# Adaptive-norm feed-forward kernel: bias of the modulated tokens moved from TensorE to VectorE, two steps reordered

## Chip, cores and metric

The kernel runs on one core of a Trainium2 chip. The metric is the device time of one execution in microseconds (us). TensorE (PE) multiplies matrices into PSUM; VectorE (DVE), ScalarE (ACT) and GpSimd (POOL) do the elementwise work, and SyncE (SP) issues most transfers. Each engine takes its own instructions in the order in which they are written, and the engines wait for each other by semaphores.

## What is computed

There are 4096 tokens (64 sequences of 64) of 256 channels, and a condition vector of 128 per sequence. Two blocks follow each other, both with a residual. Cut to what matters:

```
# block 0: a linear layer with modulated input, demodulated per sequence
styles = cond @ (affine_w / sqrt(128)).T + affine_b
dcoefs = rsqrt(sum((weight * styles)**2) + 1e-8)
y  = clip((x * styles) @ weight.T * dcoefs + bias, -256, 256)
# ... and a feed-forward with 8-bit activations and ternary weights
h  = silu(conv3(bit_linear(y, w1)))          # rows scaled to 127 / max|row|, rounded
x  = x + bit_linear(h, w2)
# block 1: a low-rank linear layer decoded from the condition, then a feed-forward
U  = cond @ W_dec + b_dec                     # per sequence, rank 30
h  = gelu((x @ U[:-1] + U[-1]) @ V @ ternary(W_fc).T)
x  = x + layernorm(h) @ ternary(W_proj).T
```

## The kernel before

The tokens go through in 8 tiles of 512 (four blocks of 128 tokens each). A loop runs over steps -1 to 9, written out in full. In step s each engine's `step` works on up to five tiles, named by letters: `a2` is tile s+2 (its modulated input is made on GpSimd), `a` is tile s+1 (modulated product, demodulation, 8-bit rounding), `b` is tile s (hidden layer, convolution, SiLU, 8-bit rounding of the hidden values), `d` is tile s-1 (second layer, residual, low rank, GELU) and `e` is tile s-2 (projection and layer norm). The weights are prepared in steps -1 to 1, and steps 2 to 6 have all five. Nothing reorders the work: the lists in the four `step` functions are the schedule, and TensorE's `fill(n)` puts n chunks of the projection of tile `e` (32 in all, 8 for each 128 tokens) into the places where it would wait. In steps 0 and 1, which have no `e`, `keep_busy(n)` puts products without use there.

The bias. y is made of a product with the modulated input times a factor per sequence and channel. Before the change the bias is added by TensorE: the setup on VectorE makes `bias_parts`, the bias divided by that factor and split into a high and a low half (L783, L787, L792, L794), and for each 128 tokens one more product adds it to the sum in PSUM:

```
mm = nc.tensor.matmul(o, sel[:, t * P:(t + 1) * P], bias_parts[:, :], start=False, stop=True)
```

`sel` picks the sequence of a token; GpSimd makes it anew for each tile behind `modulate` (L408). VectorE's `demodulate` multiplies by the factor (L866; tile 0 at L862), `clip` clips to 256 and takes the maximum of each row (L873, L876), and `quantise` makes the scale in four small instructions (L883 to L889) and one more (L895), and rounds (L891, L900). From tile 1 on the factor comes by a DMA from a copy in memory (`load_demod`).

Around it. `hidden_max` takes the maximum over the hidden values in two halves (L934), TensorE transposes it (`transpose_max`, L1312), `hidden_scale` makes scales of it (L942 to L953), `spread_scale` spreads them over the partitions (L1321), `hidden_quantise` rounds to 8 bits (L963), and ScalarE's `cast_hidden` brings that to bf16 (L658). `split_z` (L984) makes the low half of z, on which the second half of `transpose_xq` (L1277) and the products of `fc` wait. `low_part` (L908) makes the low half of the transposed tokens. `ln_tile` (L1007 to L1014) makes the statistics of the layer norm for 128 tokens, GpSimd's `inverse_root` (L464) the root, and `finish_tile` (L1023) scales and adds and gives the projection's bank free (`pbank_free`). GpSimd also sums squares (`sum_squares`), adds the projected norm bias to the residual (`keep_x1`, L505), and adds the decoder's bias to its coefficients (`decoder_bias`, L437, two instructions over 128x1920). VectorE's `decoder_last` (L832 to L836) makes the high and low halves of the last row of U in step 1, and GpSimd's `combined_low` (L451) the low half of the combined weight.

Of the kernel before, what the change touches and what calls it, by code (L numbers as in the profile page):

```python
# [22 lines left out]
P = 128  # L23
# [4 lines left out]
def adaln_ffn_program(  # L28
# [41 lines left out]
    with ExitStack() as ctx:  # L70
        def sb(name, shape, dt=F32):
            return ctx.enter_context(nc.sbuf_tensor(name, shape, dt))
# [14 lines left out]
        hid_max = sb("hid_max", [P, GT])  # L87
        bias_s = hid_max[:, 0:C]
        demod_s = hid_max[0:BATCHES, C:2 * C]
        demod_rows = nc.dram_tensor("demod_rows", (BATCHES, C), F32, kind="Internal").ap()  # L90
        style = sb("style", [P, CK, BATCHES])
        demod_parts = sb("demod_parts", [P, C], F32R)
        bias_parts = sb("bias_parts", [P, C], F32R)
        w1q = sb("w1q", [P, CK, HID], F32R)
# [92 lines left out]
        demod_split = sem("demod_split")  # L187
        bias_split = sem("bias_split")
        w1_quant = sem("w1_quant")
# [189 lines left out]
        def _(pool):  # L379
# [13 lines left out]
            def modulate(g):  # L393

                n = num(g)
                pool.wait_ge(ld_xt[g[1] % 2], 16 * (half_of(g) + 1))
                pool.wait_ge(setup_dve, 3)
                wait_past(pool, y_psum, 2 * n)
                if isinstance(n, int) and n == 1:
                    pool.wait_ge(xq_ready, TT)  # L400
                for k in range(CK):
                    nc.gpsimd.tensor_tensor(  # L402
                        xm[:, k, :].rearrange("p (b t) -> p b t", b=GB),
                        xt_in[:, g[1] % 2, k, :].rearrange("p (b t) -> p b t", b=GB),
                        style[:, k, bass.ds(n * GB, GB)].unsqueeze(2).broadcast_to([P, GB, SEQ]),
                        ALU.mult).then_inc(xm_ready, 1)
                pool.wait_ge(consts_ready, 10)
                nc.gpsimd.tensor_copy(  # L408
                    sel[:, :].rearrange("p (b t) -> p b t", b=GB),
                    ident2[:, bass.ds(n * GB, GB)].bitcast(F32).unsqueeze(2).broadcast_to([P, GB, SEQ]))\  # L410
                  .then_inc(sel_ready, 1)
# [29 lines left out]
            def combined_low():  # L441

                pool.wait_ge(sel_ready, 4)
                for m in range(2):
# [63 lines left out]
            def step(j, s):  # L508
# [3 lines left out]
                if isinstance(j, int) and s == 0:  # L512
                    ternary_raw(2, "fc", fc_quant)
                if a2 is not None:
                    modulate(a2)
                if isinstance(j, int) and s == 0:
                    scaled_proj()
                    decoder_bias(0)
                    decoder_bias(1)
                if isinstance(j, int) and s == 1:  # L520
# [17 lines left out]
        def _(act):  # L538
# [48 lines left out]
            def take_first_demod(u):  # L587

                act.wait_ge(demod_psum, u + 1)
                act.wait_ge(bias_split, 1)  # L590
                nc.scalar.activation(demod_b[:, u, :], (hbank[1] if u else gbank[0])[:, :], ACT.Copy)\
                  .then_inc(demod_ready, 1)
# [157 lines left out]
        def _(dve):  # L750
# [5 lines left out]
            for k in range(CK):  # L756
# [24 lines left out]
            nc.vector.tensor_tensor(t2, t2, t1, ALU.mult).then_inc(setup_dve, 1)  # L781
            dve.wait_ge(ld_bias, 16)
            nc.vector.tensor_tensor(ssum, ssum, bias_s[:, :], ALU.mult).then_inc(demod_step, 1)  # L783
            dve.wait_ge(setup_dve, 9)
            nc.vector.tensor_copy(demod_parts[:, :], t2).then_inc(demod_step, 1)
            dve.wait_ge(demod_step, 4)
            nc.vector.tensor_tensor(root, ssum, t2, ALU.mult).then_inc(setup_dve, 1)  # L787
            nc.vector.tensor_tensor(demod_parts[64:128, :], demod_b[64:128, 0, C:2 * C],
                                    demod_parts[64:128, :].bitcast(F32), ALU.subtract).then_inc(demod_split, 1)
            nc.vector.tensor_copy(demod_s, demod_b[0:BATCHES, 0, C:2 * C]).then_inc(demod_kept, 1)  # L790
            dve.wait_ge(setup_dve, 10)
            nc.vector.tensor_copy(bias_parts[:, :], root).then_inc(demod_step, 1)  # L792
            dve.wait_ge(demod_step, 5)
            nc.vector.tensor_tensor(bias_parts[64:128, :], demod_b[64:128, 0, 0:C],  # L794
                                    bias_parts[64:128, :].bitcast(F32), ALU.subtract).then_inc(bias_split, 1)

            def weight_scale(n):
# [71 lines left out]
            def clip(g):  # L869

                n = num(g)
                dve.wait_ge(y_scaled, 2 * n + 2)
                nc.vector.tensor_scalar(y[:, :, :], y[:, :, :], 256.0, -256.0, ALU.min, ALU.max)\  # L873
                  .then_inc(y_clipped, 1)
                dve.wait_ge(y_clipped, n + 1)
                nc.vector.tensor_reduce(y_stat[:, 0, :], y[:, :, :], AX_X, ALU.max,  # L876
                                        apply_absolute_value=True).then_inc(y_maxed, 1)
# [159 lines left out]
            def step(j, s):  # L1037
# [48 lines left out]
                if e is not None:  # L1086
                    ln_tile(e, 1)
                if b is not None:
                    hidden_scale(b)
                if a is not None:  # L1090
                    low_part(a, 1)
                if setup == -1:
                    fc_sum()
                if e is not None:
                    finish_tile(e, 1)
                if b is not None:
# [30 lines left out]
        def _(pe):  # L1127
# [91 lines left out]
            def first_modulated():  # L1219

                pe.wait_ge(xm_ready, CK)
                for t in range(TT):
                    for k in range(CK):
                        nc.tensor.matmul(first_bank(t)[:, 0:C],
                                         xm[:, k, t * P:(t + 1) * P], modw_s[:, k, :], start=(k == 0), stop=False)
                weight_total(0)
                pe.wait_ge(sel_ready, 1)
                pe.wait_ge(demod_split, 1)
                for t in range(TT):
                    mm = nc.tensor.matmul((hbank[1] if t >= 2 else gbank[0])[:, t % 2 * C:(t % 2 + 1) * C],  # L1230
                                          sel[:, t * P:(t + 1) * P], demod_parts[:, :], start=True, stop=True)
                    if t % 2:
                        mm.then_inc(demod_psum, 1)
                pe.wait_ge(bias_split, 1)
                for t in range(TT):
                    mm = nc.tensor.matmul(first_bank(t)[:, 0:C],
                                          sel[:, t * P:(t + 1) * P], bias_parts[:, :], start=False, stop=True)
                    if t % 2:
                        mm.then_inc(y_psum, 1)

            def modulated(g, u):

                n = num(g)
                if u == 0:
                    pe.wait_ge(sel_ready, n + 1)
                    pe.wait_ge(xm_ready, CK * n + CK)
# [3 lines left out]
                for h in range(2):  # L1250
                    t = 2 * u + h
                    o = gbank[1 - u][:, h * C:(h + 1) * C]
                    for k in range(CK):
                        nc.tensor.matmul(o, xm[:, k, t * P:(t + 1) * P], modw_s[:, k, :], start=(k == 0),  # L1254
                                         stop=False)
                    mm = nc.tensor.matmul(o, sel[:, t * P:(t + 1) * P], bias_parts[:, :], start=False, stop=True)
                mm.then_inc(y_psum, 1)
# [175 lines left out]
            def step(j, s):  # L1433
# [89 lines left out]
                if d is not None:  # L1523
                    low_rank(d)
                fill(2 if b is not None else 3)
                if setup == 1:
                    keep_busy(5, pbank[1])
                if d is not None:
                    spread_z(d)
                fill(2 if b is not None else 3)  # L1530
                if a is not None:
# [15 lines left out]
                if b is not None:  # L1547
                    transpose_max(b)
                fill(3 if b is not None else 0)
                if b is not None:  # L1550
# [80 lines left out]
```

## Time and profile before

| | |
|---|---|
| median of 3 runs | 386.0 us (383.53 to 386.69) |
| profiled execution, its own time | 382.18 us |
| its span on the core | 380.4 us |
| mean granted TensorE clock | 0.993 of full speed |

The span is the time from the first to the last instruction of the program; what the execution takes beside it is 1.8 us. All rows below are of the profiled execution, and their times count from the start of its span.

### The profile page before, as it was taken

What the parts mean: (1) busy time and instruction counts of PE and PEld (TensorE: products, weight loads), DVE (VectorE), ACT (ScalarE), POOL (GpSimd) and SP (SyncE); (2) the same over time, 40 slices, a digit from 0 to 9 for tenths busy, and PEclk for the clock granted to TensorE, in tenths of its full rate; (3) what the DMA queues carried; (4) which work ended last, traced back from release to release, by engine and by line L of the source; (5) the groups of instructions that cost most, each with busy time, mean ns of one, the idle gap of its engine ahead of it and who ended that gap; (6) DMA issues with size and microseconds to landing.
All of it is one profiled execution on the core that took longest, in us unless ns stands there. A gap on an engine that the chain in (4) does not pass through costs nothing. (4 is left out here: it accounts for less than half of the span.)

```text
span 380.4 us, 5855 instructions
## 1 busy us (share of the span) xinstructions
PE 354.0 (93%) x1982; PEld 296.6 (78%) x1982; DVE 307.5 (81%) x601; ACT 271.2 (71%) x373; POOL 177.6 (47%) x190
## 2 busy tenths in 40 slices
PE   2989989999869999999999999999999999999995
PEld 2777879778657878787888788878788788778885
DVE  1895997998868989898989898989897975984542
ACT  1636893986799569965997699768986799673800
POOL 3135369415769406950596049703950295022131
PEclk9999989999999999999999999999999999999999
DMA  8996221050005001500142013101200000010011
GB/s 240 418 379 199 57 62 51 0 165 2 2 0 158 10 2 55 146 22 0 57 96 72 0 56 74 38 0 47 68 1 0 24 33 2 1 56 2 0 57 55
DMA packets 17453, 25.73 MB, mean 68 GB/s; under 512 B 2000, under 2 KB 14480, under 8 KB 16656
## 3 DMA queue, kind: packets, MB, share of 16 engines
q1 hardware_dynamic: 16848, 25.16, 20.5%
q8 instruction: 16, 0.26, 0.3%
q10 hardware_dynamic: 576, 0.20, 0.2%
q14 instruction: 13, 0.11, 0.1%
HBM read 21.09 MB, written 4.26 MB: 67 GB/s over the span
## 5 line engine op out<-in xcount | busy, mean ns | idle before, releaser
L1418 PE MATMUL pbank<-wst,gelu 128*128 128x258 f32 x512 | 124.9, 385 | 1.5 <-DVE xs L1023 1.5
L1418 PEld LDWEIGHTS pbank<-wst,gelu 128*128 128x128 f32 x512 | 92.6, 190 | 13.3 <-issue 2.0
L464 POOL TENSOR_TENSOR rstd<-ln_stat,minus_half 128x1 f32<-128x1 f32 x32 | 18.0, 561 | 130.8 <-DVE ln_stat L1014 130.8
L585 ACT ACTIVATE hid<-cv 128x512 f32<-128x512 f32 x64 | 71.3, 1169 | 2.7 <-DVE cv L924 2.1
L916 DVE SCALAR_TENSOR_TENSOR cv<-hbank,convw_s,cv 128x504 f32<-128x504 f32 x64 | 46.8, 740 | 16.8 <-ACT cv L578 16.7
L578 ACT ACTIVATE cv<-hbank,convb_s,convw_s 128x512 f32<-128x512 f32 x64 | 48.0, 773 | 9.2 <-PE hbank L1298 6.8
L658 ACT ACTIVATE hq<-hq_int 128x1024 bf16<-128x1024 int8 x32 | 36.2, 1131 | 24.6 <-DVE hq_int L963 24.6
L1298 PE MATMUL hbank<-xq_hi,w1q 128*128 128x512 f32 x128 | 42.8, 415 | 6.1 <-DVE cv L924 4.9
L485 POOL TENSOR_TENSOR square_sum<-square_sum,square 128x512 f32<-128x512 f32 x36 | 46.3, 1285 | 2.9 <-POOL square_sum L485 0.4
L924 DVE SCALAR_TENSOR_TENSOR cv<-hbank,convw_s,cv 128x504 f32<-128x504 f32 x64 | 46.8, 734 | 0.0
L1298 PE MATMUL hbank<-xq_lo,w1q 128*128 128x512 f32 x128 | 40.2, 395 | 0.0
L963 DVE TENSOR_TENSOR hq_int<-hid,gbank 128x1024 int8<-128x1024 f32 x32 | 37.5, 1214 | 0.8 <-PE gbank L1321 0.8
L934 DVE TENSOR_REDUCE hid_max<-hid 128x256 f32<-128x2048 f32 x16 | 36.5, 2280 | 0.8 <-ACT hid L585 0.7
L600 ACT ACTIVATE gelu<-hbank 128x512 f32<-128x512 f32 x64 | 32.8, 612 | 3.7 <-PE hbank L1404 3.7
L1298 PEld LDWEIGHTS hbank<-xq_hi,w1q 128*128 128x128 f32 x128 | 21.3, 189 | 14.3 <-DVE cv L924 10.2
L1344 PE MATMUL gbank<-w2q,hq 128*128 128x256 bf16 x256 | 29.3, 273 | 0.5 <-ACT hq L658 0.5
L402 POOL TENSOR_TENSOR xm<-xt_in,style 128x512 f32<-128x512 f32 x16 | 17.2, 1095 | 25.0 <-DVE y L900 13.6
L1344 PEld LDWEIGHTS gbank<-w2q,hq 128*128 128x128 bf16 x256 | 24.4, 98 | 5.5 <-issue 1.6
L1298 PEld LDWEIGHTS hbank<-xq_lo,w1q 128*128 128x128 f32 x128 | 24.0, 188 | 5.8
L1254 PE MATMUL gbank<-modw_s,xm 128*128 128x256 f32 x112 | 28.1, 379 | 0.0
L505 POOL TENSOR_TENSOR xs<-x,lnb_proj 128x256 f32<-128x256 f32 x32 | 23.2, 752 | 4.1 <-DVE x L976 4.1
L472 POOL TENSOR_TENSOR square<-gelu 128x512 f32<-128x512 f32 x24 | 24.7, 1042 | 0.0
(162 smaller groups left out, 602.0 us busy)
## 6 DMA issues: line engine op xcount, KB each, us to landing
xt_in<-in_x_t SPq DMA_DIRECT2D x8, 512.0 KB, 6.3
xs<-in_x SPq DMA_DIRECT2D x8, 512.0 KB, 5.9
demod_b<-demod_rows SPq DMA_DIRECT2D x14, 256.0 KB, 4.1
out<-xs SPq DMA_DIRECT2D x7, 512.0 KB, 2.9
xs<-in_dec_w SPq DMA_DIRECT2D x1, 2816.0 KB, 16.4
hid<-in_w_t SPq DMA_DIRECT2D x1, 1024.0 KB, 6.6
xs<-in_dec_w SPq DMA_DIRECT2D x1, 1024.0 KB, 6.7
gelu<-in_w_t SPq DMA_DIRECT2D x1, 1024.0 KB, 8.9
```

The source lines that it names most:

```text
L485: nc.gpsimd.tensor_tensor(total, total, square[:, c % 4, :], ALU.add)\
L578: nc.scalar.activation(cv[:, c % 4, :], hbank[c % 4][:, :], ACT.Identity, bias=convb_s[:, c:c + 1], scale=convw_s[:, c, 1:2]).then_inc(tap ...
L585: nc.scalar.activation(hid[:, :, c], cv[:, c % 4, :], ACT.Silu).then_inc(silu_done, 1)
L600: nc.scalar.activation(gelu[:, p, c, :], hbank[c % 4][:, :], ACT.Gelu).then_inc(gelu_done, 1)
L658: nc.scalar.activation(hq[:, :, t * P:(t + 1) * P], hq_int[:, t * P:(t + 1) * P, :].rearrange("p t c -> p c t"), ACT.Copy)\
L916: nc.vector.scalar_tensor_tensor(out=o[:, :, 1:SEQ], in0=h[:, :, 0:SEQ - 1], scalar=convw_s[:, c, 0:1], in1=o[:, :, 1:SEQ], op0=ALU.mult, ...
L924: nc.vector.scalar_tensor_tensor(out=o[:, :, 0:SEQ - 1], in0=h[:, :, 1:SEQ], scalar=convw_s[:, c, 2:3], in1=o[:, :, 0:SEQ - 1], op0=ALU.mu ...
L934: nc.vector.tensor_reduce(hid_max[:, half], hid[:, half, :], AX_X, ALU.max, apply_absolute_value=True).then_inc(hid_maxed, 1)
L963: nc.vector.tensor_tensor(hq_int[:, at, :], hid[:, at, :], gbank[0][:, at].unsqueeze(2).broadcast_to([P, P, HC]), ALU.mult)\
L1298: mm = nc.tensor.matmul(hbank[c % 4][:, :], w1q[:, k, c * P:(c + 1) * P], q[:, k, :], start=(m == 0), stop=(m == len(parts) - 1))
L1344: mm = nc.tensor.matmul(gbank[u][:, h * C:(h + 1) * C], hq[:, c, t * P:(t + 1) * P], w2q[:, c, :], start=(c == 0), stop=(c == HC - 1))
L1418: nc.tensor.matmul(pj[:, 0:C + 2], gelu[:, p, c, t * P:(t + 1) * P], wst[:, c, :], start=(c == 0), stop=(c == HC - 1))
```

## The change

Five edits go together.

- The bias is added by VectorE: `clip` waits for the bias to be loaded, adds it to y over all 512 tokens, waits for that and goes on as before. The 28 products with `bias_parts` in `modulated` and the 4 in `first_modulated` go, and with them the four setup instructions that make `bias_parts`. The bias gets a buffer of its own.
- `sel` is made for tile 0 alone; `combined_low` waits for the modulated input instead, and `modulated` no longer waits for `sel`. ScalarE's `take_first_demod` waits for the split and the copy of the factor instead of the split of the bias.
- GpSimd adds the decoder's bias in step 1, ahead of `modulate(a2)` and when the first tap of tile 1 is done, instead of at the end of its step 0.
- VectorE's `finish_tile(e, 1)` stands directly behind `ln_tile(e, 1)`, ahead of `hidden_scale`, instead of behind `low_part(a, 1)`.
- The fills of steps with `b`: 3 and 1 instead of 2 and 2 ahead of and behind `spread_z`, and 4 instead of 3 behind `transpose_max`.

```
             def modulate(g):
...
                         ALU.mult).then_inc(xm_ready, 1)
+                if n > 0:
+                    return
                 pool.wait_ge(consts_ready, 10)
...
             def combined_low():
-                pool.wait_ge(sel_ready, 4)
+                pool.wait_ge(xm_ready, 4 * CK)
...
+                if s == 1:
+                    pool.wait_ge(tap1_done, HC + 1)
+                    decoder_bias(0)
+                    decoder_bias(1)
                 if a2 is not None:
                     modulate(a2)
                 if isinstance(j, int) and s == 0:
                     scaled_proj()
-                    decoder_bias(0)
-                    decoder_bias(1)
...
-                act.wait_ge(bias_split, 1)
+                act.wait_ge(demod_split, 1)
+                act.wait_ge(demod_kept, 1)
...
-            dve.wait_ge(ld_bias, 16)
-            nc.vector.tensor_tensor(ssum, ssum, bias_s[:, :], ALU.mult).then_inc(demod_step, 1)
-            nc.vector.tensor_tensor(root, ssum, t2, ALU.mult).then_inc(setup_dve, 1)
-            nc.vector.tensor_copy(bias_parts[:, :], root).then_inc(demod_step, 1)
-            nc.vector.tensor_tensor(bias_parts[64:128, :], demod_b[64:128, 0, 0:C],
-                                    bias_parts[64:128, :].bitcast(F32), ALU.subtract).then_inc(bias_split, 1)
...
             def clip(g):
                 n = num(g)
+                dve.wait_ge(ld_bias, 16)
                 dve.wait_ge(y_scaled, 2 * n + 2)
+                nc.vector.tensor_tensor(y[:, :, :], y[:, :, :], bias_s[:, :].unsqueeze(1).broadcast_to([P, TT, C]),
+                                        ALU.add).then_inc(y_biased, 1)
+                dve.wait_ge(y_biased, n + 1)
                 nc.vector.tensor_scalar(y[:, :, :], y[:, :, :], 256.0, -256.0, ALU.min, ALU.max)\
...
                 if e is not None:
                     ln_tile(e, 1)
+                    finish_tile(e, 1)
                 if b is not None:
                     hidden_scale(b)
                 if a is not None:
                     low_part(a, 1)
                 if setup == -1:
                     fc_sum()
-                if e is not None:
-                    finish_tile(e, 1)
...
             def modulated(g, u):
                 if u == 0:
-                    pe.wait_ge(sel_ready, n + 1)
...
-                        nc.tensor.matmul(o, xm[:, k, t * P:(t + 1) * P], modw_s[:, k, :], start=(k == 0),
-                                         stop=False)
-                    mm = nc.tensor.matmul(o, sel[:, t * P:(t + 1) * P], bias_parts[:, :], start=False, stop=True)
+                        mm = nc.tensor.matmul(o, xm[:, k, t * P:(t + 1) * P], modw_s[:, k, :], start=(k == 0),
+                                              stop=(k == CK - 1))
...
-                fill(2 if b is not None else 3)
+                fill(3)
...
-                fill(2 if b is not None else 3)
+                fill(1 if b is not None else 3)
...
-                fill(3 if b is not None else 0)
+                fill(4 if b is not None else 0)
```

## Rows read from the trace of the kernel before

**Rows 1.** The page, part 1: busy us (share of the span) xinstructions.

```profile
PE 354.0 (93%) x1982; PEld 296.6 (78%) x1982; DVE 307.5 (81%) x601; ACT 271.2 (71%) x373; POOL 177.6 (47%) x190
```

**Rows 2.** Timeline of VectorE, steps 3 and 4: start us, us, instruction, [idle before <-releaser].

```profile
179.10 2.34 DVE L963 TENSOR_TENSOR hq_int<-hid,gbank 128x1024 int8<-128x1024 f32 x2
...
196.31 0.74 DVE L916 SCALAR_TENSOR_TENSOR cv<-hbank,convw_s,cv 128x504 f32<-128x504 f32 x1 [0.57 <-ACT cv L578]
...
201.14 0.70 DVE L873 TENSOR_SCALAR y<-y 128x1024 f32<-128x1024 f32 x1
...
209.87 0.69 DVE L984 TENSOR_TENSOR z_parts<-gbank,z_parts 64x512 fp32r<-64x512 f32 x1
...
215.42 0.69 DVE L942 TENSOR_REDUCE h_stat<-gbank 128x4 f32<-128x512 f32 x1 [1.04 <-PE gbank L1312]
...
218.04 2.34 DVE L963 TENSOR_TENSOR hq_int<-hid,gbank 128x1024 int8<-128x1024 f32 x2
```

**Rows 3.** Timeline of ScalarE, the same stretch.

```profile
180.41 1.15 ACT L658 ACTIVATE hq<-hq_int 128x1024 bf16<-128x1024 int8 x1 [2.49 <-DVE hq_int L963]
```

**Rows 4.** Timeline of TensorE, the same stretch.

```profile
210.71 0.63 PE L1277 MATMUL gbank<-ident,y 128*128 128x128 f32 x4
...
214.78 0.60 PE L1312 MATMUL gbank<-ident,hid_max 128*128 128x128 f32 x4
```

**Rows 5.** Timeline of GpSimd, the same stretch.

```profile
201.24 1.07 POOL L408 CAST sel<-ident 128x512 fp32r<-128x512 f32 x1
202.28 2.78 POOL L505 TENSOR_TENSOR xs<-x,lnb_proj 128x256 f32<-128x256 f32 x4
```

**Rows 6.** Timeline of VectorE: the row statistics in step 0 and in step 3.

```profile
47.44 0.17 DVE L883 TENSOR_TENSOR y_stat<-y_stat,floor 128x4 f32<-128x4 f32 x1
...
48.38 0.16 DVE L895 TENSOR_TENSOR y_back<-y_stat,wstat 128x4 f32<-128x4 f32 x1
...
203.13 0.57 DVE L883 TENSOR_TENSOR y_stat<-y_stat,floor 128x4 f32<-128x4 f32 x1
...
205.12 0.15 DVE L895 TENSOR_TENSOR y_back<-y_stat,wstat 128x4 f32<-128x4 f32 x1
```

**Rows 7.** Groups by line, whole span: busy us, mean ns | idle before, releaser.

```profile
L963 DVE TENSOR_TENSOR hq_int<-hid,gbank 128x1024 int8<-128x1024 f32 x32 | 37.5, 1214 | 0.8 <-PE gbank L1321 0.8
...
L1256 PE MATMUL gbank<-bias_parts,sel 128*128 128x256 f32 x28 | 13.1, 468 | 0.0
...
L437 POOL TENSOR_TENSOR u_all<-u_all,decb_s 128x1920 f32<-128x1920 f32 x2 | 8.0, 4003 | 0.0
```

**Rows 8.** Timelines of VectorE and TensorE, step 0.

```profile
36.70 0.69 DVE L866 TENSOR_TENSOR y<-gbank,demod_b 128x512 f32<-128x512 f32 x1 [2.48 <-issue]
...
53.92 0.15 DVE L801 TENSOR_SCALAR wstat<-pbank 128x1 f32<-128x1 f32 x1
...
54.12 4.62 PE L1146 MATMUL pbank<-demod_parts 128*128 128x256 f32 x24
```

**Rows 9.** Timelines of ScalarE, VectorE and GpSimd, step 1.

```profile
67.20 1.42 ACT L578 ACTIVATE cv<-hbank,convb_s,convw_s 128x512 f32<-128x512 f32 x2
...
73.89 0.23 DVE L834 CAST u_last_parts<-x 128x128 fp32r<-128x128 f32 x1
...
86.31 3.23 DVE L900 TENSOR_SCALAR y<-y,y_back 128x256 f32<-128x256 f32 x4
...
93.24 0.69 DVE L984 TENSOR_TENSOR z_parts<-gbank,z_parts 64x512 fp32r<-64x512 f32 x1 [1.51 <-ACT z_parts L635]
...
75.14 2.05 POOL L402 TENSOR_TENSOR xm<-xt_in,style 128x512 f32<-128x512 f32 x2 [5.59 <-PE gbank L1256]
...
86.74 5.41 POOL L451 TENSOR_TENSOR g_parts<-cv,g_parts 32x512 fp32r<-32x512 f32 x4 [9.00 <-ACT cv L620]
```

**Rows 10.** Timeline of VectorE, step 7.

```profile
328.05 0.69 DVE L942 TENSOR_REDUCE h_stat<-gbank 128x4 f32<-128x512 f32 x1 [0.24 <-PE gbank L1312]
...
336.95 0.48 DVE L1023 SCALAR_TENSOR_TENSOR xs<-pbank,rstd,xs 128x256 f32<-128x256 f32 x1 [0.66 <-POOL rstd L464]
```

More of the change, by code:

```diff
@@ L87, in adaln_ffn_program @@
         hid_max = sb("hid_max", [P, GT])
-        bias_s = hid_max[:, 0:C]
         demod_s = hid_max[0:BATCHES, C:2 * C]
@@ L92, in adaln_ffn_program @@
         demod_parts = sb("demod_parts", [P, C], F32R)
-        bias_parts = sb("bias_parts", [P, C], F32R)
+        bias_s = sb("bias_s", [P, C])
         w1q = sb("w1q", [P, CK, HID], F32R)
@@ L187, in adaln_ffn_program @@
         demod_split = sem("demod_split")
-        bias_split = sem("bias_split")
+        y_biased = sem("y_biased")
         w1_quant = sem("w1_quant")
@@ L781, in _ @@
             nc.vector.tensor_tensor(t2, t2, t1, ALU.mult).then_inc(setup_dve, 1)
-            dve.wait_ge(ld_bias, 16)
-            nc.vector.tensor_tensor(ssum, ssum, bias_s[:, :], ALU.mult).then_inc(demod_step, 1)
             dve.wait_ge(setup_dve, 9)
             nc.vector.tensor_copy(demod_parts[:, :], t2).then_inc(demod_step, 1)
-            dve.wait_ge(demod_step, 4)
-            nc.vector.tensor_tensor(root, ssum, t2, ALU.mult).then_inc(setup_dve, 1)
+            dve.wait_ge(demod_step, 3)
             nc.vector.tensor_tensor(demod_parts[64:128, :], demod_b[64:128, 0, C:2 * C],
@@ L790, in _ @@
             nc.vector.tensor_copy(demod_s, demod_b[0:BATCHES, 0, C:2 * C]).then_inc(demod_kept, 1)
-            dve.wait_ge(setup_dve, 10)
-            nc.vector.tensor_copy(bias_parts[:, :], root).then_inc(demod_step, 1)
-            dve.wait_ge(demod_step, 5)
-            nc.vector.tensor_tensor(bias_parts[64:128, :], demod_b[64:128, 0, 0:C],
-                                    bias_parts[64:128, :].bitcast(F32), ALU.subtract).then_inc(bias_split, 1)
             def weight_scale(n):
@@ L1223, in first_modulated @@
                     for k in range(CK):
-                        nc.tensor.matmul(first_bank(t)[:, 0:C],
-                                         xm[:, k, t * P:(t + 1) * P], modw_s[:, k, :], start=(k == 0), stop=False)
+                        mm = nc.tensor.matmul(first_bank(t)[:, 0:C],
+                                              xm[:, k, t * P:(t + 1) * P], modw_s[:, k, :], start=(k == 0),
+                                              stop=(k == CK - 1))
+                    if t % 2:
+                        mm.then_inc(y_psum, 1)
                 weight_total(0)
@@ L1233, in first_modulated @@
                         mm.then_inc(demod_psum, 1)
[L1234 to L1239, printed above, removed]
             def modulated(g, u):
@@ L1253, in modulated @@
                     for k in range(CK):
-                        nc.tensor.matmul(o, xm[:, k, t * P:(t + 1) * P], modw_s[:, k, :], start=(k == 0),
-                                         stop=False)
-                    mm = nc.tensor.matmul(o, sel[:, t * P:(t + 1) * P], bias_parts[:, :], start=False, stop=True)
+                        mm = nc.tensor.matmul(o, xm[:, k, t * P:(t + 1) * P], modw_s[:, k, :], start=(k == 0),
+                                              stop=(k == CK - 1))
                 mm.then_inc(y_psum, 1)
```

## The prediction

> **What bounds the kernel now.** Start with the busy shares on the page: TensorE is busy 93% of the span, VectorE 81% [rows 1]. That invites the reading "TensorE is the limit, so taking products off it pays". It has to be tested by asking whose waiting closes a step. Steps 2 to 6 repeat: `hidden_quantise` starts at 179.10 in step 3 and at 218.04 in step 4 [rows 2], 38.94 us later; from step 1 to step 6 there are five such periods, alike within 0.2. Follow one period through the timelines. ScalarE stands still for 2.49 us until VectorE hands it the first quantised hidden tile, at 180.41 [rows 3]; from there it has casts, squares, taps, the table load and SiLUs without a gap, and VectorE's taps wait for it, for the last time at 196.31 [rows 2]. From there VectorE has no gap: taps, residual, clip at 201.14, statistics and rounding of the next tile, half of the hidden maximum, `split_z` at 209.87 [rows 2]. TensorE starts the second half of the transposed tokens at 210.71, just as `split_z` (209.87 + 0.69 = 210.56) ends; it comes to the transposed maximum at 214.78 [rows 4]. VectorE, idle for 1.04 us, goes on at 215.42 with `hidden_scale`, then low part, tile 1's scaling, and the next `hidden_quantise` at 218.04 [rows 2]. So the period is a loop: ScalarE, VectorE from 196.31 to 210.56, TensorE for 4.1 us, VectorE again. The bias products of the modulated tokens are in none of these links.
>
> **The bias products.** 28 of them run in the tiles after the first, 13.1 us of overlapping busy time in all [rows 7]; 24 products of the same shape, issued back to back in step 0, take 4.62 us, 0.19 each [rows 8], so they occupy at most 28 x 0.19 = 5.4 us; between that and nothing I take 3. They lie between the hidden products of a step, while ScalarE and VectorE set the pace; their removal lets TensorE reach its next wait earlier. I cost it at nothing, down to -3 if TensorE were the bound.
>
> **The addition.** `clip` gets an addition over 128x1024 with two SBUF operands ahead of it, and a wait on it. The nearest row is the quantising product over 128x1024, 1.21 us [rows 7]; bounds 1.1 (the pace of two of them in a row, 2.34 for both less overlap, [rows 2]) and 1.4. With the wait I take 1.25. Queued behind it on VectorE are clip, statistics, rounding, `hidden_max` and `split_z`, all on the loop.
>
> **GpSimd against VectorE.** Look at the small statistics behind the clip. From the first of them to the product at L895 tile 1 needs 48.38 - 47.44 = 0.94 us, a steady tile 205.12 - 203.13 = 1.99 [rows 6]. In the steady tile `keep_x1` runs on GpSimd at that time, four additions from 202.28 to 205.06 [rows 5], and the first statistic, 0.57 instead of 0.17 us, ends where the second of them does. The reverse shows too: the cast of `sel`, which goes, takes 1.07 us under the clip [rows 5]. So the two engines stop each other, per instruction, and there are 1.05 us of it in a period. Without the cast `keep_x1` could begin at 201.3, and the statistics come 1.25 us later; if they met nothing, the addition would net 1.25 - 1.05 = 0.2. But the first of the four additions will be waiting when the VectorE addition ends, and goes ahead of the clip (0.7 us lost there less what the clip has anyway to wait for the addition, about 0.55), and the others fall under the statistics as before: about 1.1 us again. I take +1.25 net, bounds 0.2 and 1.35.
>
> The Trainium skill, "SBUF — State Buffer", section "Who interferes with whom", says that a VectorE instruction with two SBUF inputs, or in a two-port mode, and a GpSimd instruction that reads SBUF exclude each other for a whole instruction, and that issue order decides who waits. The statistics and the cast agree with it; by its rule on issue order the waiting `keep_x1` goes first, and without that rule the sum would be lower by about 0.3 us a period.
>
> **Tile 1 scaled early.** `finish_tile(e, 1)` moves ahead of `hidden_scale`. It waits for GpSimd's root: 0.66 us behind the statistics elsewhere [rows 10]. In steps 2 to 6 the 1.04 us in which VectorE waits for the transposed maximum [rows 2] cover that wait, and nearly the scaling itself (0.66 + 0.4). In return `hidden_quantise` comes 0.4 earlier behind `hidden_scale`; but `fill(4)`, one product more than now, stands ahead of `spread_scale`, on which `hidden_quantise` waits too, and takes a part back: I take -0.3, bounds -0.4 and 0. The fills ahead of and behind `spread_z` only trade places inside TensorE's slack. A steady period: 1.25 - 0.3 = +0.95; five of them +4.75 (bounds -1 and +6.7). In step 7 the cover is only 0.24 us [rows 10], and `hidden_scale` waits for root and scaling: 0.66 + 0.4 - 0.24, less what is saved behind it and partly lost to `spread_scale`: +0.6 (0.2 to 0.7). `hidden_quantise`, casts and the last tile stand behind it.
>
> **Setup and step 0.** Four VectorE instructions on the bias go from the setup chain and the addition of tile 0 comes in; the balance, about half a us either way, ends in front of tile 1's demodulation, which waits 2.48 us for its DMA, to 36.70 [rows 8]. The DMA hangs on transfers that are queued ahead of it on SP, not on VectorE. From 36.70 on VectorE has no idle time worth naming to 53.92, where `weight_scale(1)` [rows 8] releases the 24 filler products, behind which the transposed maximum stands: tile 1's addition costs its 1.25 (0.8 to 1.4; GpSimd is idle then).
>
> **Decoder bias, now in step 1.** Two GpSimd additions of 4.0 us each [rows 7] now start when ScalarE's first tap of tile 1 is done, at about 68.0 (67.20 plus one of two taps, [rows 9]), and end at about 76.0. VectorE's taps read PSUM and one SBUF operand, and in the steady steps they run beside GpSimd's sums unhindered. But `decoder_last` comes in the middle: a rounding copy at 73.89, SBUF to SBUF [rows 9], and then a subtraction of two SBUF operands. The copy would wait for the second addition, to 76.0; then `modulate(3)`, queued behind the additions and ready, starts a product of 1.0 us (2.05 for two, [rows 9]), and the subtraction waits for that. VectorE, whose taps, clip and maximum are the chain of step 1, loses 2.1 + 0.8 = 2.9 us. `combined_low` follows ScalarE, which is late by the same 2.9, while the roundings are late by 2.9 + 1.25; so its four subtractions of about 1.35 us hit four roundings instead of the two that now stretch L900 to 3.23 us [rows 9]: +2.1. Of these 6.2 us the 1.51 that VectorE waits for z at 93.24 [rows 9] swallow as much: +4.7, of which 1.25 is the addition (bounds 1.2, if GpSimd blocks nothing new, and 6).
> So the taps of step 1 hide the 8 us, and the cover has a hole where `decoder_last` stands. Nobody waits for the additions themselves: low rank of tile 0 comes behind the combined weight, and `modulate(3)` is needed in step 2.
>
> The Trainium skill, "SBUF — State Buffer", section "Who interferes with whom", would make both the copy and the subtraction wait for the end of a whole 4 us instruction; no row of this trace shows a wait of that length, only those of up to about 1.3 us.
>
> **Sum.** 1.25 + 4.7 + 4.75 + 0.6 = +11.3 us on the profiled execution, 382.18 to about 393.5. The profiled execution lies 3.8 below the median of 386.0, so I put the median at 397.
>
> **Rivals.**
> (a) The forecast: the loop through VectorE takes the additions, and step 1 stalls: 397. Chance 0.58.
> (b) GpSimd's long additions let short VectorE instructions pass, so `decoder_last` doesn't stall; step 1 gives 1.25 + 2.1 - 1.5 = 1.9, and the sum is 8.5: 394.5. For it: no wait so long is in the trace; against: the statistics waited for each GpSimd instruction to its end [rows 5, 6]. 0.14.
> (c) The statistics get clear of `keep_x1`, so a steady addition nets 0.2 and a period -0.1: 1.25 + 4.7 - 0.5 + 0.6 = 6: 392. For it: the cast of `sel` no longer stands ahead of `keep_x1`; against: the clip itself would then meet it. 0.10. With (b) besides: 389; 0.06.
> (d) Not slower: TensorE is the bound in the steady steps. Then products that leave give back 3 us, and tile 1's move gives its 0.3 in each of five steps, 1.5, while the additions vanish under it: -4.5, 381.5. It decides if VectorE's tail can move by more than a us before TensorE waits; for it stand the 93% [rows 1], against it that TensorE starts at 210.71 exactly behind `split_z` [rows 2, 4]. 0.08.
> (e) Beyond 401, step 1 costing more than 6: 0.04.
>
> **How the numbers follow.** A measurement of this kernel tells about 1% from no change, 3.9 us: faster means under 382.1, slower over 389.9. Slower are (a), (b), (c): 0.82, less a little for bounds that reach lower, 0.80. Same: (b) with (c), part of (d) and that little: 0.15. Faster: the rest of (d), 0.05. The range leaves out (d) and (e), and takes in the rest with the bounds of its terms: 388 to 401.
>
> **What would show it.** Period of `hidden_quantise` in steps 2 to 6: 39.9 (forecast), 38.8 (c), 38.0 to 38.5 (d). Addition about 1.2 long, the clip behind it stretched from 0.70 to about 1.2. `split_z` still ending just ahead of the second transposed half. In step 1 the rounding copy of `decoder_last` 2 us long and ending with the decoder bias; roundings of tile 2 from 86.31 stretched. In step 7 a wait of about 0.6 for the root ahead of `hidden_scale`. I am wrong if the copy goes through at 0.2 us, or if the period stays at 38.9 although the addition is there: then VectorE's tail had room that I did not see.

## The result

The changed kernel takes 395.5 us (median of 4 runs, 393.5 to 397.7), the kernel before 384.8 beside it: ratio 1.031, 95% interval 1.025 to 1.037, so 10.7 us slower. The profiled execution took 396.49 us with a span of 394.7. Single executions of most kernels, before included, lie up to some 18 us above the fastest of their kernel, and where one was profiled TensorE had half its clock for up to 31 us of step 0; the ratios leave them out, and the experiments are compared by their steps from step 1 on.

The page, part 1, of the changed kernel answers to [rows 1]. TensorE has fewer instructions and as much busy time; VectorE's busy time rose by 13.4 us.

```profile
PE 354.6 (90%) x1950; PEld 296.9 (75%) x1950; DVE 320.9 (81%) x605; ACT 271.7 (69%) x373; POOL 178.4 (45%) x183
```

The start of the first `hidden_quantise` of each step, read from VectorE's timelines, cuts the span into pieces. Each cell is the time from one start to the next in us; the first column is the start in step 0. Both kernels take 50.1 to 50.2 us after step 7's start.

| kernel | step 0 | 1 | 2 | 3 | 4 | 5 | 6 | 7 |
|---|---|---|---|---|---|---|---|---|
| before | 62.55 | 38.73 | 38.86 | 38.95 | 38.94 | 39.19 | 38.70 | 34.30 |
| changed | 65.66 | 44.94 | 40.12 | 39.81 | 39.83 | 39.82 | 39.37 | 34.99 |
| products out | 62.76 | 38.76 | 40.06 | 38.68 | 38.71 | 38.69 | 38.74 | 34.31 |
| decoder bias late | 64.06 | 43.03 | 39.86 | 38.89 | 38.90 | 39.25 | 38.66 | 34.34 |
| tile 1 early | 72.31 | 38.74 | 39.03 | 38.73 | 38.65 | 38.90 | 38.05 | 35.01 |
| keep_x1 late | 71.49 | 39.10 | 38.81 | 38.69 | 38.68 | 38.69 | 38.67 | 34.29 |
| vector bias alone | 70.29 | 41.69 | 40.35 | 40.05 | 40.08 | 40.05 | 39.64 | 34.31 |
| changed, decoder bias back | 77.68 | 40.58 | 40.09 | 39.82 | 39.83 | 39.84 | 39.30 | 35.00 |
| changed, keep_x1 late | 64.55 | 44.78 | 39.14 | 38.89 | 38.86 | 38.86 | 38.90 | 34.97 |
| changed, bias behind decoder_last | 67.78 | 41.56 | 40.11 | 39.82 | 39.83 | 39.84 | 39.36 | 34.99 |
| maximum ahead | 80.49 | 38.69 | 38.34 | 37.81 | 37.74 | 37.74 | 37.74 | 34.28 |
| maximum ahead, tile 1 early | 62.67 | 38.75 | 38.46 | 38.08 | 38.08 | 38.06 | 37.80 | 34.64 |
| vector bias, retuned | 66.03 | 40.62 | 39.05 | 39.03 | 39.03 | 39.03 | 39.03 | 34.60 |
| maximum ahead, fillers | 64.61 | 38.76 | 38.65 | 37.77 | 37.75 | 37.74 | 37.75 | 34.32 |

So the span grew by 3.1 up to step 0, 6.2 in step 1, 4.3 in steps 2 to 6 and 0.7 in step 7: 14.3 us, of which some 3.4 is put down to TensorE's clock in steps 0 and 1 of this one execution (below); the medians differ by 10.7.

A steady period, step 4, VectorE's timeline, answers to [rows 2]. Read it from the added instruction on: the addition takes 1.21 us, the clip 1.11 where it took 0.70, the first statistic 0.68 instead of 0.57. The statistics as a whole, to the product at L894, take 217.69 - 216.24 = 1.45 us instead of 1.99 [rows 6]; so the addition with its wait, 1.25, and 0.41 of the clip come in, and 0.54 goes.

```profile
190.53 2.35 DVE L962 TENSOR_TENSOR hq_int<-hid,gbank 128x1024 int8<-128x1024 f32 x2
...
212.59 1.21 DVE L869 TENSOR_TENSOR y<-y,bias_s 128x1024 f32<-128x1024 f32 x1
213.84 1.11 DVE L872 TENSOR_SCALAR y<-y 128x1024 f32<-128x1024 f32 x1
...
216.24 0.68 DVE L882 TENSOR_TENSOR y_stat<-y_stat,floor 128x4 f32<-128x4 f32 x1
...
217.69 0.16 DVE L894 TENSOR_TENSOR y_back<-y_stat,wstat 128x4 f32<-128x4 f32 x1
...
222.44 0.69 DVE L983 TENSOR_TENSOR z_parts<-gbank,z_parts 64x512 fp32r<-64x512 f32 x1
...
227.62 0.48 DVE L1022 SCALAR_TENSOR_TENSOR xs<-pbank,rstd,xs 128x256 f32<-128x256 f32 x1 [0.66 <-POOL rstd L465]
228.02 0.68 DVE L941 TENSOR_REDUCE h_stat<-gbank 128x4 f32<-128x512 f32 x1
...
230.36 2.35 DVE L962 TENSOR_TENSOR hq_int<-hid,gbank 128x1024 int8<-128x1024 f32 x2
```

`split_z` stands 31.91 us behind the first `hidden_quantise` instead of 30.77, so 1.14 later; from `hidden_scale` to the next `hidden_quantise` it is 2.34 instead of 2.62. TensorE's timeline [rows 4] and GpSimd's [rows 5] of the same stretch: TensorE now stands still until `split_z` is done, and `keep_x1` needs 4.24 us for its four additions instead of 2.78, stopped by VectorE's addition as it stops the clip.

```profile
223.28 0.63 PE L1270 MATMUL gbank<-ident,y 128*128 128x128 f32 x4 [1.46 <-DVE z_parts L983]
```

```profile
212.65 4.24 POOL L506 TENSOR_TENSOR xs<-x,lnb_proj 128x256 f32<-128x256 f32 x4
```

Step 1, timelines of GpSimd, VectorE and TensorE, answers to [rows 9]. The rounding copy of 0.23 us takes 2.18 and ends just behind the decoder bias (71.13 + 7.96 = 79.09); the subtraction behind it takes 1.03. TensorE waits 2.94 us for the taps that stand behind both, and 0.4 us after it comes back its clock falls to half. The last hidden products then take 83.25 - 81.71 = 1.54 us instead of 1.04, and the W2 products 4.80 instead of 3.67.

```profile
71.13 7.96 POOL L438 TENSOR_TENSOR u_all<-u_all,decb_s 128x1920 f32<-128x1920 f32 x2 [8.16 <-ACT cv L581]
```

```profile
76.99 2.18 DVE L829 CAST u_last_parts<-x 128x128 fp32r<-128x128 f32 x1
79.21 1.03 DVE L831 TENSOR_TENSOR u_last_parts<-x,u_last_parts 64x128 fp32r<-64x128 f32 x1
...
86.44 0.88 DVE L975 SCALAR_TENSOR_TENSOR x<-gbank,h_back,xs 128x256 f32<-128x256 f32 x2 [1.58 <-PE gbank L1337]
...
94.21 2.97 DVE L890 TENSOR_SCALAR y<-y,y_stat 128x256 f32<-128x256 f32 x3
97.10 3.23 DVE L899 TENSOR_SCALAR y<-y,y_back 128x256 f32<-128x256 f32 x4
```

```profile
81.71 0.88 PE L1291 MATMUL hbank<-xq_hi,w1q 128*128 128x512 f32 x2 [2.94 <-DVE cv L923]
...
83.25 4.80 PE L1337 MATMUL gbank<-w2q,hq 128*128 128x256 bf16 x32
```

TensorE's clock by stretches (busy us and instructions of each engine, then PEclk, DMA share, GB/s): half (1.2 GHz) from 51.4 to 61.7 in step 0, from 82.2 to 85.6 in step 1 and from 119.7 to 123.1 in step 2. In the kernel before it was half from 54.6 to 58.0 and in neither of the other two. In step 2 TensorE waits about 3 us for the taps in all 14 profiles here (2.72 to 3.00), and in all but that of the kernel before its clock falls in the wait or within 1.8 us of its end. So step 2, which grew by 1.26 us where steps 3 and 4 grew by 0.86 and 0.89, is not a clean measure of the addition.

```profile
51.50:61.60 10.10, 9.80 (x46) 9.81 (x47) 7.64 (x13) 5.85 (x9) 9.04 (x9) 0.50 0.31 105
62.00:82.00 20.00, 16.38 (x80) 13.25 (x79) 17.59 (x26) 13.02 (x16) 10.98 (x7) 1.00 0.00 1
82.20:85.50 3.30, 3.30 (x15) 2.03 (x14) 2.66 (x5) 2.69 (x4) 0.00 (x0) 0.50 0.55 142
```

In step 0 VectorE waits for the transposed maximum behind TensorE's products at half clock for 2.90 us, where it waited 1.10 before:

```profile
62.31 0.69 DVE L941 TENSOR_REDUCE h_stat<-gbank 128x4 f32<-128x512 f32 x1 [2.90 <-PE gbank L1305]
```

Step 7, VectorE's timeline, answers to [rows 10]: the wait for the root stands ahead of `hidden_scale` now.

```profile
342.11 0.48 DVE L1022 SCALAR_TENSOR_TENSOR xs<-pbank,rstd,xs 128x256 f32<-128x256 f32 x1 [0.66 <-POOL rstd L465]
342.51 0.68 DVE L941 TENSOR_REDUCE h_stat<-gbank 128x4 f32<-128x512 f32 x1
```

### The profile page after: what moved, and what is told of

It is laid out like the page before. It is cut to its first block and busy times, and to the rows that moved or that the text cites. A ratio compares the mean times of both kernels' runs of the same rounds, so it can differ in the third digit from the quotient of the medians.

```text
span 394.7 us, 5796 instructions
## 1 busy us (share of the span) xinstructions
PE 354.6 (90%) x1950; PEld 296.9 (75%) x1950; DVE 320.9 (81%) x605; ACT 271.7 (69%) x373; POOL 178.4 (45%) x183
## 5 line engine op out<-in xcount | busy, mean ns | idle before, releaser
L1291 PE MATMUL hbank<-xq_hi,w1q 128*128 128x512 f32 x128 | 45.7, 439 | 11.9 <-DVE cv L923 10.9
L1291 PE MATMUL hbank<-xq_lo,w1q 128*128 128x512 f32 x128 | 41.5, 406 | 0.0
L1337 PE MATMUL gbank<-w2q,hq 128*128 128x256 bf16 x256 | 30.5, 279 | 1.1 <-ACT hq L662 1.1
L506 POOL TENSOR_TENSOR xs<-x,lnb_proj 128x256 f32<-128x256 f32 x32 | 29.5, 955 | 4.0 <-DVE x L975 4.0
L1291 PEld LDWEIGHTS hbank<-xq_lo,w1q 128*128 128x128 f32 x128 | 24.8, 194 | 6.1
L1248 PE MATMUL gbank<-modw_s,xm 128*128 128x256 f32 x112 | 26.5, 379 | 0.0
L672 ACT ACTIVATE xq_hi<-gbank 128x512 fp32r<-128x512 f32 x16 | 9.5, 598 | 23.6 <-PE gbank L1270 23.6
```

The source lines that it names most:

```text
L1291: mm = nc.tensor.matmul(hbank[c % 4][:, :], w1q[:, k, c * P:(c + 1) * P], q[:, k, :], start=(m == 0), stop=(m == len(parts) - 1))
L1337: mm = nc.tensor.matmul(gbank[u][:, h * C:(h + 1) * C], hq[:, c, t * P:(t + 1) * P], w2q[:, c, :], start=(c == 0), stop=(c == HC - 1))
```

## The experiments

The theory is the forecast: VectorE decides, its additions are paid in full, and step 1 stalls at `decoder_last`. Its main rivals are (d), TensorE is the bound, and (b), short VectorE instructions pass long GpSimd ones.

**Products out** (from before).

```diff
-  matmul(..., modw_s[:, k, :], start=(k == 0), stop=False)
-  mm = matmul(o, sel[...], bias_parts[:, :], start=False, stop=True)
+  mm = matmul(..., modw_s[:, k, :], start=(k == 0), stop=(k == CK - 1))
```

> The kernel before with the bias products of the modulated tokens and the later casts of sel taken out, and nothing added: the bias of the modulated layer is left out of the computation. Theory (the steady period is set by ScalarE, VectorE and the last transposes, the products lie in TensorE's slack): the period of hidden_quantise stays at 38.9 +- 0.3 us, the time within 2 us of before. Rival (TensorE bounds the steady steps): 3 us come back at once, about 0.5 per period, so 38.4 and a time of 381 to 382; VectorE's tail would then show no gain of its own.

Measured: ratio 0.997 (0.994 to 0.999), period 38.69 in steps 3 to 6; step 2 took 40.06, with TensorE at half clock from 109.5 to 116.4. TensorE comes to the W2 products 195.97 - 180.26 = 15.71 us behind `hidden_quantise`, before 194.84 - 179.10 = 15.74: the products' place was slack. The quarter of a us per period is VectorE's: with the cast of `sel` gone its statistics take 1.74 instead of 1.99 us [rows 6]. Rival (d) falls. The W2 products in TensorE's timelines, of this run and of the kernel before:

```profile
195.97 3.67 PE L1342 MATMUL gbank<-w2q,hq 128*128 128x256 bf16 x32
```

```profile
194.84 3.67 PE L1344 MATMUL gbank<-w2q,hq 128*128 128x256 bf16 x32
```

**Decoder bias late** (from before).

```diff
+  if s == 1:
+      pool.wait_ge(tap1_done, HC + 1)
+      decoder_bias(0); decoder_bias(1)
   modulate(a2)
```

> The kernel before with one part of the change alone: decoder bias in step 1, behind the first tap of tile 1. Theory: the rounding copy of decoder_last waits about 2.1 us for the second addition and the subtraction 0.8 behind it, so step 1 costs 2.9 us at VectorE; one or two more if TensorE, which then waits longer, is granted the lower clock afterwards; the slack of 1.5 us at z may swallow as much. Time +2 to +4 us; steps 0 and 2 to 7 as before. Rival (a short copy passes a long GpSimd instruction, step 1's loss in the changed kernel comes from the bias addition instead): 0 within 1 us.

Measured: ratio 1.011 (1.008 to 1.015), step 1 +4.3, and +1.0 in step 2, which was not expected (half clock there from 117.7 to 121.1). VectorE's and TensorE's timelines:

```profile
75.40 2.20 DVE L836 CAST u_last_parts<-x 128x128 fp32r<-128x128 f32 x1
77.63 1.03 DVE L838 TENSOR_TENSOR u_last_parts<-x,u_last_parts 64x128 fp32r<-64x128 f32 x1
```

```profile
80.14 1.22 PE L1300 MATMUL hbank<-xq_hi,w1q 128*128 128x512 f32 x2 [2.73 <-DVE cv L926]
```

Copy and subtraction cost 2.7 us more than before; TensorE had then waited 2.73 us and ran at half clock from 80.1 to 83.5, which kept VectorE waiting for W2 another 1.54. Rival (b) falls.

**Tile 1 early** (from before).

```diff
   ln_tile(e, 1)
+  finish_tile(e, 1)
   hidden_scale(b)
```

> The kernel before with one part of the change alone: tile 1 scaled behind its statistics, and the fills of TensorE placed as in the changed kernel. Theory: hidden_quantise follows hidden_scale 0.3 us sooner in steps 2 to 6 (-1.5 us in all), and step 7 is 0.5 to 0.7 later as the wait for the root stands ahead of hidden_scale there: together about -0.9 us. Rival (the wait for the root of 0.66 us is not covered in the steady steps either): +0.3 per period, together +2 us.

Measured: ratio 1.008 (0.999 to 1.018), which settles nothing, as step 0 scattered. The steps do: -0.22, -0.29, -0.29, -0.65 in steps 3 to 6 and +0.71 in step 7, as the theory has it; step 2, at half clock from 121.4 to 124.8, is 0.17 longer.

**keep_x1 late** (from before).

```diff
+  pool.wait_ge(xq_ready, TT * num(a) + TT)
+  inverse_root(e, 0)
   keep_x1(d)
```

> The kernel before with keep_x1 on GpSimd held back until the tile's rounding is done on VectorE, with the root of tile 0 ahead of it; nothing else changed. Theory (keep_x1 stretches the small statistics by 1.05 us a period, and these are on the loop): the statistics take 0.94 us as in step 0, the period of hidden_quantise falls by 0.7 to 1.05 to about 38.0, the time by 4 to 6 us. Rival one (the four additions then stop hidden_max or the scaling of tile 0 as much): 0 within 1 us. Rival two (TensorE is next to bind, its slack in the loop is small): -1 to -2 us.

Measured: ratio 1.003 (0.996 to 1.011), period 38.69. The theory's 4 to 6 us did not come; by its steps 2 to 6, together 1.1 us shorter, it is rival two. VectorE's and TensorE's timelines, with this step's `hidden_quantise` at 188.09:

```profile
212.11 0.16 DVE L888 TENSOR_TENSOR y_stat<-y_stat,floor 128x4 f32<-128x4 f32 x1
...
213.05 0.16 DVE L900 TENSOR_TENSOR y_back<-y_stat,wstat 128x4 f32<-128x4 f32 x1
...
217.80 0.69 DVE L989 TENSOR_TENSOR z_parts<-gbank,z_parts 64x512 fp32r<-64x512 f32 x1
...
224.15 0.69 DVE L947 TENSOR_REDUCE h_stat<-gbank 128x4 f32<-128x512 f32 x1 [1.84 <-PE gbank L1317]
```

```profile
219.43 0.64 PE L1282 MATMUL gbank<-ident,y 128*128 128x128 f32 x4
```

The statistics are free (0.94 us), `split_z` ends 1.06 us earlier in the step, but TensorE, with one gap of 0.16 us since the W2 products, comes to the second transposes only 0.94 us behind it. TensorE's slack in the loop was a quarter of a us.

**Vector bias alone** (the changed kernel, decoder bias, tile 1 and fills as before).

> The changed kernel with decoder bias back in step 0 and tile 1's scaling and the fills back in their old places: the bias by VectorE alone. Theory: the addition costs 1.25 us in steps 0 and 1 and about 1.0 per steady period (38.9 to 39.9 us), nothing in step 7: +7 to +8 us over before, step 1 without a wait at the copy of decoder_last (0.2 us). Rival (the addition is cheap and the loss of the changed kernel lies in step 1's decoder bias and in tile 1's move): +2 us or less. Together with the decoder bias alone (4 us) and tile 1 alone (about 0) the theory wants about the 10.7 us of the whole change.

Measured: steady period 40.05 to 40.08, +1.1; step 1 +2.96 (1.1 of it over the next kernel, with TensorE at half clock from 79.9 to 83.3); time 391.6 (one execution; all four lie between 391.6 and 405.9), +6.9 over before. The theory, not the rival, though period and step 1 lie above what it expected. The changed kernel against this one gives tile 1 alone: -0.24, -0.25, -0.23, -0.27 in steps 3 to 6, +0.68 in step 7.

**Changed, decoder bias back in step 0.**

> The changed kernel with decoder bias alone back in step 0. Theory (it costs its own wait of 2.9 us plus what TensorE's clock adds): 3 to 5.5 us less than the changed kernel, so +6 to +8 over before; step 1 is 41 us or less instead of 44.9. Rival (the addition would fill the hole anyway, so the two parts overlap): 1 us less than the changed kernel.

Measured: 391.1 us (one execution; all four lie between 391.1 and 404.2), 4.4 below the changed kernel; step 1 is 40.58, 4.36 less, and it is the step that carries the reading. What the addition alone does in step 1 is read here, in VectorE's timeline:

```profile
97.62 1.22 DVE L867 TENSOR_TENSOR y<-y,bias_s 128x1024 f32<-128x1024 f32 x1
...
101.86 2.97 DVE L888 TENSOR_SCALAR y<-y,y_stat 128x256 f32<-128x256 f32 x3
104.76 3.24 DVE L897 TENSOR_SCALAR y<-y,y_back 128x256 f32<-128x256 f32 x4
```

1.25 for itself, 2.1 as `combined_low` now meets two roundings more, less the 1.5 that VectorE waited at z: 1.85, and 40.58 - 38.73 is 1.85.

**Changed, keep_x1 late** (the edit of that name).

> The changed kernel with keep_x1 held back until the rounding of the tile is done, the root of tile 0 ahead of it. In the kernel before this freed the statistics, but the period stopped at 38.69 us where TensorE's own work came to the second transposes later than split_z. Theory: here VectorE is 1.1 us later than that, so nearly the whole 1.05 us of freed statistics and clip counts: period 38.8 to 39.0 instead of 39.8, the time 4 to 5 us below the changed kernel. Rival (GpSimd's additions stop hidden_max or the scaling instead): period 39.6 or more.

Measured: ratio to before 1.016 (1.012 to 1.019), 390.8 us, 4.7 below the changed kernel; period 38.86. Clip 0.69 and statistics 0.94 us; TensorE's wait for `split_z` falls from 1.46 to 0.70. So the meeting with `keep_x1` costs nearly 1 us a period in the changed kernel; in the kernel before its like was hidden behind TensorE.

**Changed, decoder bias behind decoder_last.**

```diff
-  pool.wait_ge(tap1_done, HC + 1)
+  pool.wait_ge(u_last_step, 3)
```

> The changed kernel with decoder bias still in step 1, but started by the end of decoder_last instead of the first tap, so that the two 4 us additions stand beside taps and clip work only. Theory (only decoder_last's two SBUF instructions were stopped): the copy takes 0.2 us again, step 1 loses 2.9 us less and TensorE's wait behind it, so 41 to 42 us instead of 44.9 and the time 3 to 4.5 us below the changed kernel. Rival (the additions, 4 us later, now stop the bias addition, clip and statistics of tile 2, and modulate of tile 3 comes late): the loss moves there, 0 to 1 us below the changed kernel.

Measured: ratio to before 1.020 (1.015 to 1.025); step 1 41.56, 3.4 below the changed kernel, as the theory has it, while the median of 393.1 is only 2.4 below. The copy takes 0.23 us and the half clock of step 1 is gone; against decoder bias in step 0 about 1 us stays, since the late GpSimd work now meets the addition and the clip, as the rival had it for a part:

```profile
79.09 0.23 DVE L829 CAST u_last_parts<-x 128x128 fp32r<-128x128 f32 x1
...
87.75 2.01 DVE L869 TENSOR_TENSOR y<-y,bias_s 128x1024 f32<-128x1024 f32 x1
89.79 1.42 DVE L872 TENSOR_SCALAR y<-y 128x1024 f32<-128x1024 f32 x1
```

**Maximum ahead** (from before, with `keep_x1` late; steps 2 to 6).

```diff
+  transpose_max(b)
   for c in range(4, HC): fc(d, [c], True)
-  transpose_max(b)
-  fill(3)
+  fill(1)
```

> The kernel before with keep_x1 held back as in the run of that name, and in steps 2 to 6 the transposed maximum put ahead of the second half of the fc products on TensorE, one fill instead of three behind it (the two go to the end). Theory (with the statistics free, TensorE's own sequence up to the transposed maximum sets the 38.69 us): hidden_scale comes 1.1 us sooner, limited then by hidden_max on VectorE; period 37.5 to 37.9, time 5 to 7 us below before. Rival one (the GELUs of the second half, now 1.1 us later, push ScalarE's casts): period 38.4 or more. Rival two (the later fills delay the next hidden products): the same.

Measured: ratio 0.985 (0.976 to 0.994), period 37.74: the theory. VectorE's wait at `hidden_scale` fell from 1.84 to 0.89 us. The gain that `keep_x1` late had hidden behind TensorE came out.

**Maximum ahead, tile 1 early** (but in step 7).

> As the run before it, and tile 1 scaled behind its statistics in all steps but step 7, as the changed kernel does it in all. Theory (hidden_quantise then comes 0.4 us sooner behind hidden_scale, but VectorE's wait for the maximum, which covers the root, is shorter by 1.1 us): the root shows, -0.3 to +0.4 per period against the run before it: no more than 1.5 us either way. Rival (TensorE's spread_scale decides): 0.

Measured: ratio 0.985 (0.980 to 0.990), period 38.08, so +0.34: the root of tile 1 is waited for (VectorE's timeline), as its cover is spent.

```profile
213.42 0.48 DVE L1028 SCALAR_TENSOR_TENSOR xs<-pbank,rstd,xs 128x256 f32<-128x256 f32 x1 [0.66 <-POOL rstd L464]
```

**Vector bias, retuned** (the same order of work, bias by VectorE).

> The same three edits of order (keep_x1 late, maximum ahead, tile 1 early but in step 7) with the bias added by VectorE instead of TensorE's products, decoder bias in step 0. Theory (VectorE is the engine that decides, TensorE's products lie beside ScalarE's taps): the addition costs its 1.2 us again: period 38.4 to 38.9 against 37.3 to 37.9 of the run with products, and 1.25 each in steps 0 and 1: 6 to 9 us over that run. Rival (in the retuned loop TensorE is what binds, and its freed 0.75 us per step pay): within 2 us of that run.

Measured: ratio to before 1.007 (1.004 to 1.011), period 39.03: 0.95 more than the run with products, and 1.9 more in step 1; by the ratios 2.3% or 8.7 us, as the theory has it; the period lies just above its 38.4 to 38.9. The products that the change removed cost less than the addition in this order of work too. In both runs VectorE waits 0.66 us for tile 1's root ahead of `hidden_scale`, and not for TensorE, so they do not show what the products cost where TensorE alone decides.

**Maximum ahead, fillers** (from "maximum ahead"; step 0).

```diff
+  if setup == 0 and c == 5:
+      pe.wait_ge(u_taken, 1)
+      keep_busy(10, pbank[0])
```

> The run with the maximum ahead (keep_x1 late, bias by products, tile 1 as before) and, in step 0, ten filler products of 0.19 us on TensorE between the modulated products of tile 1 and the hidden product that waits for VectorE's taps, where TensorE stood still for 1.2 us in the profiled kernel before and for 3.3 us in the profiled run with the maximum ahead, whose granted clock then was half from 39.9 to 70.6 us. Theory (the wait for the DMA of tile 1's demodulation, which lands at another time in each run, brings the lower clock and with it the spread of the times): no stretch at half clock begins ahead of 45 us, hidden_quantise of step 0 starts at 62 to 66 us, the median is 377 to 380 and the runs lie closer together; steps 2 to 6 at 37.7 us. Rival (the clock falls whatever TensorE does in that gap, or only later, behind 49 us): the spread stays at 15 us or more. The fillers themselves may cost up to 0.7 us.

Measured: ratio 0.985 (0.979 to 0.991), median 378.8; runs from 377.5 to 388.9, before from 381.2 to 398.5 beside them. The profile has no half clock ahead of 52.0 and `hidden_quantise` at 64.61, but TensorE still waited 1.45 us behind the fillers, and two of six runs lay 7 and 11 us over the others. One profile can't tell whether the fillers did it: open.

## Why the prediction was right, and where it was not

The forecast, 397 and slower, held (395.5); two of its terms did not hold in size. On the profiled execution, for which the sum was made, it was 3.0 us short: 396.49 for 393.5. And the time alone does not tell (a), 397, from (b), 394.5; the copy of 2.18 us does.

- **The bound** and **the bias products at nothing**: right. Products out moved TensorE's W2 products by 0.03 us and the retuned run with products beats the one without. What the prediction didn't size is how near TensorE was: its slack was 0.25 us, so the point at which rival (d) decides lay closer than it seemed, on the side of a faster VectorE. The row at 210.71 [rows 4] shows no wait: TensorE had a square sum to do from 210.33 to 210.61 and came to the transposes as `split_z` ended, so "exactly behind" was a near tie. Two smaller readings: the five periods lie within 0.25 and not 0.2 of 38.94, and the bias products occupy 0.21 us each, 28 x 0.21 = 5.9 and not at most 5.4 (two of them make a unit of `modulated` 1.96 us long where it is 1.54 in products out). Neither changes the sum.
- **The addition, steady**, +1.25 net: measured +1.1 in steps 3 and 4 and +1.0 in the mean of steps 3 to 6 (vector bias alone). The reason given, `keep_x1` waiting ahead of the clip, is in the rows: clip 0.70 to 1.11. With the 1.45 - 0.94 = 0.51 us of the statistics the meeting costs 0.92 us, for about 1.1 in the forecast. Rival (c) falls.
- **Tile 1 early**, -0.3 and +0.6 in step 7: -0.25 and +0.68. The period came out at 39.8 for a forecast of 39.9.
- **Step 0**, "tile 1's addition costs its 1.25": this term was mis-sized in the profiled execution, +3.1. The setup came out even, as forecast: tile 1's demodulation starts at 36.81 for 36.70. `weight_scale(1)` is 1.31 late (53.92 to 55.23), as forecast; the rest is TensorE at half clock from 51.4 to 61.7 instead of 54.6 to 58.0, behind a wait of 1.58 us for the late tokens: its 24 fillers take 5.43 instead of 4.62 us [rows 8], and what stands ahead of them stretches too. In the other profiles the half clock of step 0 lasted 6.8 to 30.7 us with the addition or without, but for products out (3.4), so it is not settled how much of it the addition brings.
- **Step 1**, "+4.7": mis-sized, +6.2. Every wait is as described: copy +1.95, subtraction +0.74, four roundings instead of two, the 1.5 at z swallowed. Missing is TensorE's clock: hidden and W2 products 0.50 + 1.13 us longer, and so 1.58 us for VectorE at the W2 products, in the changed kernel and in decoder bias late alike (1.54), not where the copy goes free (decoder bias behind `decoder_last`).
- The medians differ by 10.7 and not by the 14.3 of the profiles, since the profiled execution of before was at the lower end of its runs and step 0 scatters; the sum of 11.3 is close to them partly because the clock, which it lacks, takes less in other runs: the mean granted clock was 0.976 in the profiled execution and 0.978, 0.983 and 0.984 in the other three. So the closeness is in part luck; how much of it the clock explains is argued, not shown.

The Trainium skill, "SBUF — State Buffer", section "Who interferes with whom", says that a copy in a two-port mode, or an instruction with two SBUF inputs, is blocked for the whole of a GpSimd instruction that came first. The trace agrees: 2.18 us for a copy of 0.23 behind a 4 us addition, ended with it (that the copy ran in such a mode, no row shows). By the same section a reduction never contends; the one behind the clip took 1.22 us in every profile quoted here.

## What to carry to other kernels

Work taken off the busiest engine paid nothing here, as it lay in that engine's slack ahead of the W2 products; follow one period and find whose end starts the next instruction. Ahead of moving long GpSimd work, look for short VectorE copies and two-operand instructions in its new place: each of those here waited for the end of the GpSimd instruction it met (2.18 us for a copy of 0.23), and TensorE's clock can fall in the wait that follows. When freeing one engine moves nothing, look which engine reaches the same point just behind it: here two edits of order gave 1.5%, of which the first alone gave nothing (the second was not run alone).

## What the hardware showed beside that

How long TensorE has half its clock in step 0 scatters from run to run. Tile 1's demodulation starts when its DMA lands: at 36.08 us in "maximum ahead, tile 1 early" and at 38.55 in "maximum ahead". TensorE waited for the taps behind it 0.93 and 3.27 us; in the second its clock fell to half within that wait and stayed there, from 39.9 to 70.6 us, and `hidden_quantise` began 17.8 us later. The wait in TensorE's timeline, then the clock by stretches:

```profile
40.60 1.22 PE L1303 MATMUL hbank<-xq_hi,w1q 128*128 128x512 f32 x2 [3.27 <-DVE cv L929]
```

```profile
20.00:39.00 19.00, 15.84 (x89) 13.04 (x88) 12.49 (x28) 8.46 (x12) 9.77 (x7) 1.00 0.74 272
40.00:70.00 30.00, 29.40 (x130) 28.63 (x131) 19.24 (x38) 17.59 (x21) 9.25 (x9) 0.50 0.17 53
```

In the 14 profiles the clock fell there (from 39.5 to 39.9 us on) in the four with waits of 1.81, 1.99, 2.39 and 3.27 us, and not in the ten with 0.36 to 1.81. That is a pattern of single executions; the run with fillers did not settle it.
